# Asking for the gathered rows of each expert one expert sooner

## What was changed

Gathers are issued three experts ahead in GpSimd's program in place of two: the gathers of expert 2 move in front of the loop, and pass m of the loop issues the gathers of expert m+3 where it issued those of m+2. The two waits inside `gather`, the two `xe` buffers and the other engines' code are as before.

```diff
             gather(0)
             gather(1)
+            gather(2)
             for m in range(NE):
-                gather(m + 2)
+                gather(m + 3)
                 wait(pool, added, 16 * ST * m)
                 for st, (s0, w) in enumerate(slot_tiles):
```

## What the kernel has to compute

```python
idx = jnp.argsort(-score, axis=0)[:cap].T
valid = jnp.take_along_axis(routed.T, idx, 1)
w = jnp.take_along_axis(Wc.T, idx, 1) * valid
xe = xf[idx]
up = jnp.einsum('eci,eji->ecj', xe, w_up)
gate, upv = jnp.split(up, 2, axis=-1)
hact = jax.nn.silu(gate) * upv
ye = jnp.einsum('ecj,eoj->eco', hact, w_down)
out = jnp.zeros((T, C), xf.dtype).at[idx.reshape(-1)].add((w[..., None] * ye).reshape(-1, C))
```

## Baseline

| what | value |
|---|---|
| median of 3 runs | 1456.93 us (1456.52 to 1457.65) |
| the profiled execution's span | 1455.2 us |
| PE busy, share of the span | 87% |
| PE busy within 1100 to 1200 us (expert stage) | 97.59 us of 100 |
| DVE busy, same stretch | 77.70 us |
| ACT busy, same stretch | 52.86 us |
| POOL busy, same stretch | 50.18 us |

### One profiled run, no edit

The page is one execution under the profiler, slowest core; times in us unless marked ns, Lnnn a source line. Parts: engine busy times, 40 slices in busy tenths (PEclk is TensorE's granted clock), DMA queues, the critical chain, the costliest instruction groups (busy, mean ns, idle before and its releaser), DMA issues. The chain is left out here.

```text
span 1455.2 us, 33105 instructions
## 1 busy us (share of the span) xinstructions
PE 1270.3 (87%) x11891; PEld 1022.2 (70%) x11891; DVE 1212.8 (83%) x3133; ACT 893.5 (61%) x1608; POOL 482.9 (33%) x457
## 2 busy tenths in 40 slices
PE   4699999999999999999973342499999999999996
PEld 2466666666666666666652232399999999999996
DVE  5689999999999999999879878877777777777773
ACT  1377877887887887887772352545555555555552
POOL 1023233233233233232213000234545555555443
PEclk9799999999999999999996555699999999999998
DMA  8535445445445445442040600155665655655642
GB/s 243 136 93 134 114 115 133 113 115 134 111 117 134 112 116 133 113 116 59 31 145 17 93 0 0 35 178 150 182 176 148 186 172 149 191 166 152 200 120 24
DMA packets 128329, 176.69 MB, mean 121 GB/s; under 512 B 19962, under 2 KB 116620, under 8 KB 124108
## 3 DMA queue, kind: packets, MB, share of 16 engines
q1 hardware_dynamic: 110796, 153.80, 35.5%
q0 software_dynamic: 17408, 21.25, 8.9%
HBM read 133.85 MB, written 41.15 MB: 120 GB/s over the span
## 5 line engine op out<-in xcount | busy, mean ns | idle before, releaser
L797 ACT ACTIVATE at<-ps_s 128x1024 f32<-128x1024 f32 x256 | 248.4, 1027 | 5.4 <-PE ps_s L533 4.3
L2377 POOL DMA_INDIRECT out_rows<-ye,slot_token x96 | 151.3, 1576 | 228.9 <-ACT ye L2222 210.7
L247 PE MATMUL ps_s<-xet,whi 128*128 128x322 f32 x640 | 205.8, 322 | 11.0 <-DVE wlo L2292 9.5
L249 PE MATMUL ps_s<-xet,whi 128*128 128x322 f32 x640 | 199.1, 311 | 0.0
L248 PE MATMUL ps_s<-xet,wlo 128*128 128x322 f32 x640 | 198.5, 310 | 0.0
L2191 ACT ACTIVATE sg<-ps_s 128x322 f32<-128x322 f32 x160 | 70.7, 442 | 171.4 <-PE ps_s L249 171.4
L2292 DVE TENSOR_TENSOR wlo<-raw,whi 128x640 fp32r<-128x640 f32 x192 | 154.0, 818 | 2.3 <-ACT whi L2201 1.3
L2275 DVE TENSOR_TENSOR hm<-ps_s,sg 128x322 f32<-128x322 f32 x128 | 63.2, 494 | 98.4 <-ACT sg L2191 96.6
L549 PE MATMUL ps_av<-at,uv 128*16 128x257 f32 x2048 | 136.5, 384 | 1.0 <-ACT at L841 0.5
L247 PE MATMUL ps_av<-whi,hs 128*128 128x256 f32 (+1 forms) x480 | 134.5, 280 | 0.6 <-issue 0.3
L247 PEld LDWEIGHTS ps_s<-xet,whi 128*128 128x128 f32 x640 | 121.4, 190 | 19.2 <-issue 15.7
(11 more groups left out here) (393 smaller groups left out, 3561.1 us busy)
## 6 DMA issues: line engine op xcount, KB each, us to landing
raw<-in_wexp SPq DMA_DIRECT2D x32, 1280.0 KB, 6.4
halo<-gray_dram SPq DMA_DIRECT2D x96, 288.0 KB
xb<-in_x SPq DMA_DIRECT2D x64, 384.0 KB, 4.8
raw<-in_wexp SPq DMA_DIRECT2D x32, 640.0 KB, 8.1
gray_dram<-g SPq DMA_DIRECT2D x32, 256.0 KB, 3.4
out_rows<-h SPq DMA_DIRECT2D x64, 128.0 KB, 3.2
token_rows<-xf SPq DMA_DIRECT2D x64, 128.0 KB, 2.3
pre_dram<-pre SPq DMA_DIRECT2D x30, 128.0 KB, 1.7
```

The lines of the kernel that those rows point to most:

```text
L247: nc.tensor.matmul(o, lh, rh, start=first, stop=False)
L249: return nc.tensor.matmul(o, lh, rl, start=False, stop=last)
L797: nc.scalar.activation(at[:, t, 2 * i:2 * i + 2, :, 0:R].rearrange("p j k q -> p (j k) q"), ps_s[i][:, :, :, :].rearrange("p j k q -> p (j ...
L2377: nc.gpsimd.indirect_dma_start(out=out, out_offset=bass.IndirectOffsetOnAxis(ap=slot_token[0:w, 3 * m + st:3 * m + st + 1], axis=0), in_=y ...
```

## Expected

TensorE was taken to set the pace in the expert stage, about 15.5 us per expert. Taking 3.5 us of row waits from 1456.9 gave 1453.4; with a little new waiting, 1453.6 us, range 1452.2 to 1456.6.

## On the chip

The edit hardly moved the run time (-0.44%).

The changed kernel took 1450.54 us in the median (1449.73 to 1452.35, 4 runs) beside 1456.72 us (1455.84 to 1457.65, 4 runs) for the kernel before: a ratio of 0.9956, 95% interval 0.9942 to 0.997, or 6.2 us less. Measured again later, beside the experiments, it took 1452.57 us (10 runs) beside 1456.03 us (17 runs): 0.9976, interval 0.9967 to 0.9986, or 3.5 us less. Both times the gain is clear of zero; its size is uncertain between the two.

What follows compares the result with a forecast made beforehand.

Steps and rivals of the forecast that it cites:

- Which wait goes: Expert stage: TensorE's wait for the next expert's gathered rows goes, 3.5 us in 5 times; VectorE's low parts, 9.5 us, stay.
- The sum: Whole kernel: 1456.9 - 3.5 is 1453.4 us; with a little new waiting allowed for, 1453.6 us.
- 3.5 us off TensorE's path: Transposes in the expert stage: PE's waits for the next expert's rows, 3.5 us in 5 times, are taken away.
- The weight loads' 5.0 us in seven waits: Expert stage: the same rows' wait read on the weight loads, 5.0 us in 7 times, partly overlapping PE's 3.5 us.
- Why it was tight: Between experts: ye, third addition, gathers and a landing of 6.20 us only just fit one expert, about 15.5 us.
- a loop of addition, gathers and landing: From one expert's last addition at 1110.65, through the last gather at 1115.20, to the next transposes at 1121.44; just fits.
- Nothing added: Expert stage: number of transfers and order against weight loads hardly change, GpSimd hardly waits, nothing gives the wait back.
- the new condition on `row_weight`: GpSimd's gathers: `row_weight` must have read its buffer first; its piece starts 1126.60, first gather 1128.41, so hardly any wait.
- The feared way to a slower kernel: `row_weight` late, GpSimd stands at gathers: 0.2 us in each of 30 experts, about 1459.5 us; slower by over 0.2%: 0.06.

## Afterwards

### Why the prediction was wrong in size

The forecast was 1453.6 us, in a range of 1452.2 to 1456.6, for one reason: TensorE's transposes of gathered rows would stop waiting. The measured 1450.54 us lies below the range.

*Which wait goes.* Right. **The main cause of the gain is that the transposes no longer wait for the gathered rows.** Before, one execution lost 5.8 us by them between experts 2 and 31 (451.52 us against 445.72 us). After, every transpose group from expert 2 on starts 0.11 to 0.12 us after the matmul before it. Moving the gathers ahead of just one addition brought nearly the same pace (446.10 us, and 1452.1 us in time beside 1456.54 us), and asking sooner for the last experts' rows alone, from expert 28 on, took 2.64 us from the 48.50 us between experts 28 and 31. So it is a lead of a few microseconds that counts, not another order of all transfers.

*The sum.* This step failed: "3.5 us off TensorE's path". The term was too small; the trace shows 5.8 us in its place. The 3.5 us were PE's idle time before the transposes, five waits. But matmuls overlap in the profile: ahead of the transposes they start every 0.12 us and each is booked for 0.28 us, so the first 0.16 us of each late start is booked as busy. Counted from start to start, the five cost 4.3 us. Smaller delays that book little or nothing, and the 0.06 us by which the matmul after a late group follows later, bring it to 5.8 us. The weight loads' 5.0 us in seven waits, also read before, was the nearer figure and was passed over. A repeat of the same comparison gave 3.5 us less (1456.03 to 1452.57 us). That is the size that was forecast, but no support for the sum, as the idle time counts only a part of each wait. The waits themselves vary from one execution to the next: with the old order of the gathers 3.2 us were lost between experts 2 and 28 in one trace and 2.1 us in another.

*Why it was tight.* Half right. The prediction read the chain as a loop of addition, gathers and landing that only just fits an expert. It took the 6.2 us of landing as given. With a memset of an unused buffer ahead of them on GpSimd the gathers of the old order started 0.95 us later, and the kernel took 3.0 us more, not one delay for each expert: the median landing time fell from 6.1 to 5.2 us. Loading only half of the up-weights in the old order removed every such wait from expert 2 on, with a landing time of 4.8 us, and brought 1452.19 us beside 1456.03 us. So the gathers were late because they share the DMA engines with 1920 KB of weights issued within the same microseconds; at one expert the last gather landed at 1121.40 us and the last weights at 1121.2 us. The change does not relieve that collision (the landing time is 6.1 us as before); it gives the gathers an expert's time to sit it out.

*Nothing added.* Right. In the trace the additions and weight loads keep their places: ahead of the transposes of expert 12 the first load is issued 1.35 us behind the start of the third addition before, and 1.34 us after. GpSimd met the new condition on `row_weight` once, for 9.1 us, where it first runs ahead, and no other engine waited for it. The feared way to a slower kernel, GpSimd standing at the gathers in every expert, does not occur: the gathers still start 0.30 us behind the third addition.

What stays open: why the long waits fell at experts 5, 12, 21, 29 and 30; how the 6.2 us of the first comparison and the 3.5 us of the second come to differ by 2.7 us; and where about 2 us of the 3.0 us that the memset cost the old order went. In its trace the stretch from expert 2 to 31 grew by 0.5 us, and the first transposes came 0.7 us later behind GpSimd's first instruction of the stage; the spans of the two traced executions differ by 1.0 us.

### What to carry to other kernels

Where an engine's instructions overlap in the profile, read a wait from the start of the instruction before to the start of the late one, or count instructions in equal stretches; the idle column gave 3.5 us of 5.8 us here. Before treating a transfer's time to landing as its own, see what else the DMA engines carry in those microseconds: delay the transfer a little, and if it lands at the same moment, suspect them, and test it by taking bytes away from them. When a buffer is free long before it is refilled, asking earlier in the same program can hide such a collision without removing it; here that cost nothing.

### What the runs showed of the hardware that was not expected

An indirect gather of up to 128 rows of about 1 KB has no fixed time to landing. At the start of the stage, with no weight load under way (the next was issued at 943.00 us), the last gather of the first expert, 66 rows, landed 2.81 us after its issue; the chain of waits of the changed kernel (start us, us, what):

```profile
940.17 2.81 DMA xe<-token_rows,slot_token
943.03 1.35 PE ps_f L2162 x6
```

Under the weight loads the gathers of 128 and 66 rows together took 6.1 us in the median, and 4.8 us with half of the up-weights. The Trainium skill, "DMA: Bandwidth & Descriptors", section "Anatomy of one DMA — SWDGE (gpsimd) path", gives about 2.0 us plus the bytes over 436 GB/s for one transfer. For these 66 rows (68 KB) that is an estimate of 2.2 us, 0.6 us below the 2.81 us measured without the loads.

The start of the stage varies from one execution to the next. After its wait of 10 us for the first rows PE took 9.16 us from the first transposes to the second in one execution of the changed kernel and 10.32 us in another. The stretches of the two, in that order (columns as in the busy times above; the granted clock is the third number from the right):

```profile
943.00:1000.00 57.00, 55.09 (x391) 54.00 (x391) 42.15 (x95) 27.58 (x56) 27.59 (x22) 0.96 0.61 184
```

```profile
943.00:1000.00 57.00, 55.07 (x379) 53.99 (x380) 41.08 (x93) 26.50 (x54) 27.63 (x22) 0.93 0.60 182
```

The granted clock is 0.96 and 0.93: it is back at its upper level (2.4 GHz) sooner in the first, where 391 matmuls fit in, than in the second with 379. Later, between 1000 and 1400 us, both show 1.00. So these two executions of one kernel differ by over a microsecond before the first expert is done.
